# Count building with eight PSUM banks in turn and the fp8 casts on ScalarE, and Chebyshev terms made in groups of seven blocks

## The diff under test

In the count building the bank of a piece is now (row * 13 + piece) mod 8 instead of piece mod 8; for that `pair_tables` puts row * 13 + piece in the table of bank offsets, and TensorE is given eight free banks ahead instead of five. The cast to fp8 moves from GpSimd to ScalarE, which now evacuates a piece, clears the piece before and casts the new one, in this order.

In the Chebyshev passes VectorE waits for seven strips and then makes their seven blocks of the term with one instruction for each step (two for the sum over the three parts). The seven results of a group lie in four PSUM banks, and the other four serve the next group. At the start of a pass TensorE multiplies the first 42 blocks of three strips before it waits for the last seven blocks of the term. The f32 path for large counts changes in the same way. Buffers, table bounds and the rest of the program stay.

```diff
@@ -725,12 +725,12 @@
                 step(v.tensor_scalar(packed[:, 0, :], packed[:, 0, :], float(NT - 1), None, ALU.min))
                 step(v.tensor_scalar(packed[:, 3, :], jj[:, :], float(4 * P), None, ALU.mult))
                 step(v.tensor_scalar(jm[:, :], jj[:, :], float(JB - 1), None, ALU.min))
+                step(v.scalar_tensor_tensor(jm[:, :], got[:, :, 2 * JB:LOAD].rearrange("p b o -> p (b o)"), float(JB),
+                                            jm[:, :], ALU.mult, ALU.add))
                 step(v.tensor_copy(j_i[:, :], jm[:, :]))
                 step(v.tensor_scalar(j_i[:, :], j_i[:, :], 7, 9, ALU.bitwise_and, ALU.logical_shift_left))
                 step(v.tensor_copy(packed[:, 1, :], j_i[:, :]))
-                step(v.tensor_scalar(jm[:, :], jm[:, :], 1.0, None, ALU.add))
-                step(v.scalar_tensor_tensor(packed[:, 2, :], got[:, :, 2 * JB:LOAD].rearrange("p b o -> p (b o)"), float(JB),
-                                            jm[:, :], ALU.mult, ALU.add))
+                step(v.tensor_scalar(packed[:, 2, :], jm[:, :], 1.0, None, ALU.add))
                 dve.sem_inc(s_tab, 1)
                 dve.wait_ge(s_mat, 4)
                 step(v.tensor_copy(turned[0:KB, :], ps[0:KB, 0:P]))
@@ -851,13 +851,15 @@
                             mm = nc.tensor.matmul(acc[:, bass.ds(at[v % 2 * CHUNK + u], BANK)], at_src[:, v, u, :],
                                                   at_dst[:, v, u, :], start=False, stop=True, skip_group_check=True)
                         mm.then_inc(s_pair, 1)
-                pe.wait_ge(s_free, NB * JB + 5)
+                pe.wait_ge(s_free, NB * JB + 8)
                 pe.wait_ge(s_over1, 1)
                 nc.tensor.matmul(acc[0:1, 0:1], over1[:, :], ones1[:, :], start=True, stop=True).then_inc(s_overp, 1)
 
             @block.scalar
             def _(act):
-                act.sem_inc(s_free, 5)
+                act.sem_inc(s_free, 8)
+                act.sem_inc(s_strips[0], 16)
+                act.sem_inc(s_strips[1], 16)
 
                 def save_strips(i, s0, half, n):
 
@@ -865,13 +867,24 @@
                     act.dma_start(strips8.rearrange("j p c -> p j c")[:, :, bass.ds(s0 * P, n * P)],
                                   narrow[:, half, :, 0:n * P].bitcast(U8)).then_inc(s_strips[half], 16)
 
-                def bank(b):
-                    return acc[:, (b % 8) * BANK:(b % 8) * BANK + width(b)]
-
-                def clear(n, b):
+                def bank(row, b):
+                    at = (row * JB + b) % 8 * BANK
+                    return acc[:, at:at + width(b)]
+
+                def clear(n, row, b):
 
                     act.wait_ge(s_evac, n)
-                    nc.scalar.activation(bank(b), none[:, 0:width(b)], ACT.Copy).then_inc(s_free, 1)
+                    nc.scalar.activation(bank(row, b), none[:, 0:width(b)], ACT.Copy).then_inc(s_free, 1)
+
+                def cast(i, s, half, r, b, n):
+
+                    if r == 0 and b == 0:
+                        wait_alone(act, s_strips[half], i * 16 + 16, passed_act)
+                    wait_alone(act, s_evac, n, passed_act)
+                    k = width(b) // P
+                    nc.scalar.activation(narrow[:, half, 4 * b:4 * b + k, r * P:(r + 1) * P],
+                                         wide[:, b * BANK:b * BANK + k * P].rearrange("p (j c) -> p j c", c=P), ACT.Copy,
+                                         saturate=False).then_inc(s_cast, 1)
 
                 def body(i, s, half, r, sends):
                     at = values(nc, mybir.EngineType.Activation, tabs[64:65, bass.ds(s * H16, JB)], NCH + HOTS)
@@ -882,13 +895,14 @@
                             if b == lo:
                                 wait_alone(act, s_kept[q], s * 16 + 16, passed_act)
                         w = width(b)
-                        nc.scalar.activation(wide[:, b * BANK:b * BANK + w], bank(b), ACT.Copy,
+                        nc.scalar.activation(wide[:, b * BANK:b * BANK + w], bank(half * ROWS + r, b), ACT.Copy,
                                              accum_out=part[:, bass.ds(s, 1), b:b + 1].rearrange("p o b -> p (o b)")
                                              ).then_inc(s_evac, 1)
                         if b > 0:
-                            clear(s * JB + b, b - 1)
+                            clear(s * JB + b, half * ROWS + r, b - 1)
                         elif not isinstance(s, int) or s > 0:
-                            clear(s * JB, JB - 1)
+                            clear(s * JB, half * ROWS + r - 1, JB - 1)
+                        cast(i, s, half, r, b, s * JB + b + 1)
                         for q, (lo, hi) in enumerate(QUARTERS):
                             if b == hi - 1:
                                 act.wait_ge(s_evac, s * JB + b + 1)
@@ -902,7 +916,7 @@
                 act.sem_inc(s_cast, JB)
                 act.wait_ge(s_none, 1)
                 rows_of(act, body)
-                clear(NB * JB, JB - 1)
+                clear(NB * JB, 0, JB - 1)
                 save_strips(None, NB - 1, 0, 1)
                 for q in range(len(QUARTERS)):
                     act.wait_ge(s_kept[q], 16 * (NB + 1))
@@ -916,19 +930,7 @@
                 pool.iota(real[:, :], pattern=[[0, 1]], base=0, channel_multiplier=1,
                           allow_small_or_imprecise_dtypes=True).then_inc(s_const, 1)
                 pool.memset(none[:, :], 0.0).then_inc(s_none, 1)
-                pool.sem_inc(s_strips[0], 16)
-                pool.sem_inc(s_strips[1], 16)
-
-                def body(i, s, half, r, sends):
-                    for b in range(JB):
-                        wait_alone(pool, s_evac, s * JB + b + 1, passed_pool)
-                        if r == 0 and b == 0:
-                            wait_alone(pool, s_strips[half], i * 16 + 16, passed_pool)
-                        n = width(b) // P
-                        nc.gpsimd.tensor_copy(narrow[:, half, 4 * b:4 * b + n, r * P:(r + 1) * P],
-                                              wide[:, b * BANK:b * BANK + n * P].rearrange("p (j c) -> p j c", c=P), saturate=False
-                                              ).then_inc(s_cast, 1)
-                rows_of(pool, body)
+
 
@@ -1036,10 +1038,13 @@
         parts = sb("parts", [P, 2, NB, W3], BF16, c4)
         cbuf = sb("cbuf", [P, U, NP], FP8, c4)
         y = sb("y", [P, U, D], F32, c4)
+        ys = sb("ys", [P, U, D], F32, c4)
         scaled = sb("scaled", [P, 2, NB, D], F32, c4)
         none = sb("none", [P, W3 - D], BF16, c4)
         r = sb("r", [P, U, D], F32, c4)
-        acc = [c4.enter_context(nc.psum_tensor(f"acc{u}", [P, 512], F32)) for u in range(U)]
+        acc = c4.enter_context(nc.psum_tensor("acc", [P, 2, 4, 512], F32))
+        NGR = NB // U
+        EARLY, FIRST = NB - U, 3
         s_c = [sem(f"s_c{u}") for u in range(U)]
         s_wide, s_none = sem("s_wide"), sem("s_none")
         wide = cbuf[:, :, :].rearrange("p u c -> p (u c)").bitcast(F32)[:, 0:NP]
@@ -1047,7 +1052,11 @@
         s_strip, s_accfree, s_parts, s_term = sem("s_strip"), sem("s_accfree"), sem("s_parts"), sem("s_term")
         s_kept = [sem("s_kept0"), sem("s_kept1")]
         s_prep4, s_root, s_root_in = sem("s_prep4"), sem("s_root"), sem("s_root_in")
-        s_y, s_v, s_hi, s_r, s_mid = sem("s_y"), sem("s_v"), sem("s_hi"), sem("s_r"), sem("s_mid")
+        s_y, s_ys, s_v, s_hi, s_r, s_mid = sem("s_y"), sem("s_ys"), sem("s_v"), sem("s_hi"), sem("s_r"), sem("s_mid")
+
+        def of_strip(p, u, lo, hi):
+            return acc[:, p, u % 4, u // 4 * W3 + lo:u // 4 * W3 + hi]
+
         pack2 = RecordsOfLayer2(nc, sb, c4, "c", sem, edges2, AT_CHEB, 0, IN_CHEB)
         with nc.Block() as block:
             @block.sync
@@ -1103,38 +1112,50 @@
 
             @block.tensor
             def _(pe):
-                def strip(slot, n_div, n, u):
-                    pe.wait_ge(s_c[u], 16 * (n_div + 1))
-                    wait_alone(pe, s_accfree, n + 1, passed_pe)
+                def strip(slot, gi, p, u, some):
+                    for s in some:
+                        mm = nc.tensor.matmul(of_strip(p, u, 0, W3), cbuf[:, u, s * P:(s + 1) * P],
+                                              parts[:, slot, s, :], start=(s == 0), stop=(s == NB - 1))
+                    return mm
+
+                def wide_strip(slot, n, p, u):
+                    wait_alone(pe, s_wide, 16 * (n + 1), passed_pe)
+                    nc.tensor.matmul(of_strip(p, u, D, W3), parts[:, slot, 0, 0:P], none[:, :], start=True, stop=True)
                     for s in range(NB):
-                        mm = nc.tensor.matmul(acc[u][:, 0:W3], cbuf[:, u, s * P:(s + 1) * P],
-                                              parts[:, slot, s, :], start=(s == 0), stop=(s == NB - 1))
-                    mm.then_inc(s_strip, 1)
-
-                def wide_strip(slot, n, u):
-                    wait_alone(pe, s_wide, 16 * (n + 1), passed_pe)
```

(116 more changed lines are left out.)

## The computation

```python
def lhat(v):
    return segment_sum(w[:, None] * v[src], dst, num_segments=N) + diag_w * v
tx = lhat(node_emb)
out = tx_prev @ weights[0] + tx @ weights[1]
for k in range(2, K):                       # K = 16
    tx_new = 2.0 * lhat(tx) - tx_prev
    out = out + tx_new @ weights[k]
    tx_prev, tx = (tx, tx_new)
```

## The kernel as it stood

| | before |
|---|---|
| time, median of 3 | 11640.25 us |
| profiled execution, time | 11637.53 us |
| profiled execution, span | 11635.8 us |
| PE busy | 8517.8 us (73%) |
| PEld busy | 7118.4 us (61%) |
| DVE busy | 6381.4 us (55%) |
| ACT busy | 2428.0 us (21%) |
| POOL busy | 6835.6 us (59%) |
| HBM read, written | 878.67 MB, 306.90 MB |

### One profiled run, no edit

The page is one execution under the profiler, slowest core; times in us unless marked ns, Lnnn a source line. Parts: engine busy times, 40 slices in busy tenths (PEclk is TensorE's granted clock), DMA queues, the critical chain, the costliest instruction groups (busy, mean ns, idle before and its releaser), DMA issues. The chain is left out here.

```text
span 11635.8 us, 254859 instructions
## 1 busy us (share of the span) xinstructions
PE 8517.8 (73%) x67760; PEld 7118.4 (61%) x67762; DVE 6381.4 (55%) x25763; ACT 2428.0 (21%) x7376; POOL 6835.6 (59%) x7283
## 2 busy tenths in 40 slices
PE   5888888845555589999999879999997633333336
PEld 4666666611111189999999768888886433333336
DVE  8444444467778755555555156666665244444442
ACT  1333333324444400000000022222222000000000
POOL 2777777722222266676675147777774377777750
PEclk9999999976666699999999555555555555555557
DMA  4111111134444389898888222222222111111123
GB/s 165 32 32 32 32 32 32 32 104 148 149 147 142 121 238 264 265 265 263 266 265 262 83 49 51 51 51 51 51 51 36 37 21 21 21 21 21 21 40 116
DMA packets 916068, 1187.16 MB, mean 102 GB/s; under 512 B 547134, under 2 KB 735407, under 8 KB 909055
## 3 DMA queue, kind: packets, MB, share of 16 engines
q1 hardware_dynamic: 380818, 806.04, 23.2%
q0 software_dynamic: 211744, 150.26, 7.6%
q10 hardware_dynamic: 323406, 229.86, 6.7%
HBM read 878.67 MB, written 306.90 MB: 102 GB/s over the span
## 5 line engine op out<-in xcount | busy, mean ns | idle before, releaser
L1110 PE MATMUL acc<-parts,cbuf 128*128 128x144 bf16 x36015 | 2262.9, 227 | 73.0 <-DVE parts L1198 47.4
L1110 PEld LDWEIGHTS acc<-parts,cbuf 128*128 128x128 fp8e4 x36015 | 2260.6, 98 | 75.2 <-issue 75.2
L300 POOL DMA_INDIRECT sorted<-record_s,row_s x1616 | 1638.1, 1014 | 704.6 <-issue 701.9
L2217 POOL DMA_INDIRECT sorted<-record2c,row2c x1616 | 1553.3, 961 | 684.4 <-issue 526.2
L1376 POOL DMA_INDIRECT got<-u_table,ring x1668 | 1582.3, 949 | 516.0 <-issue 395.9
L1376 POOL DMA_INDIRECT got<-r_table,ring x1668 | 1582.1, 948 | 512.0 <-issue 474.3
L1752 PE MATMUL sum<-got,onehot 128*128 128x48 f32 x3336 | 801.0, 415 | 1311.6 <-issue 966.2
L1752 PEld LDWEIGHTS sum<-got,onehot 128*128 128x128 f32 x3336 | 742.8, 328 | 1369.8 <-issue 1007.1
L851 PE MATMUL acc_b<-at_dst,at_src 128*128 128x512 bf16 x2272 | 886.5, 552 | 782.1 <-DVE at_dst L955 318.5
L928 POOL CAST narrow_b<-wide_b 128x512 fp8e4<-128x512 f32 (+1 forms) x637 | 418.0, 658 | 1255.3 <-ACT wide_b L885 1253.0
L851 PEld LDWEIGHTS acc_b<-at_dst,at_src 128*128 128x128 bf16 x2272 | 279.7, 123 | 1389.3 <-issue 1356.2
(11 more groups left out here) (317 smaller groups left out, 13752.8 us busy)
## 6 DMA issues: line engine op xcount, KB each, us to landing
cbuf<-strips SPq DMA_DIRECT2D x784, 784.0 KB
counts<-wide_b ACTq DMA_DIRECT2D x98, 768.0 KB, 3.3
counts<-wide_b ACTq DMA_DIRECT2D x49, 1024.0 KB
strips<-narrow_b ACTq DMA_DIRECT2D x12, 3136.0 KB, 14.6
sorted<-fill_s SPq DMA_DIRECT2D x53, 688.0 KB
rec_b<-sorted SPq DMA_DIRECT2D x106, 344.0 KB
rec<-sorted SPq DMA_DIRECT2D x421, 86.0 KB
record_s<-in_attr ACTq DMA_DIRECT2D x404, 80.0 KB, 2.5
```

What stands on the lines that cost most here:

```text
L300: pool.indirect_dma_start(out=sorted1, out_offset=bass.IndirectOffsetOnAxis(ap=row[:, u, j:j + 1].bitcast(U32), axis=0), in_=record[:, u, ...
L1110: mm = nc.tensor.matmul(acc[u][:, 0:W3], cbuf[:, u, s * P:(s + 1) * P], parts[:, slot, s, :], start=(s == 0), stop=(s == NB - 1))
L2217: pool.indirect_dma_start(out=self.out, out_offset=bass.IndirectOffsetOnAxis(ap=self.row[:, b, t:t + 1].bitcast(U32), axis=0), in_=self.re ...
```

## On the chip

The edit hardly moved the run time (-0.17%).

The changed kernel takes 11623.88 us (median of 20 runs, 11614.25 to 11632.2) against 11643.31 us for the kernel before in runs beside it. The ratio is 0.9983, with a 95% interval of 0.9977 to 0.9989: faster by 19 us or 0.17%, where 332 us had been forecast; a gain within 0.2% had been given a chance of 0.03. The profiled execution has a span of 11621.3 us.

A forecast was written before the change was run, and what follows sets the result against it. The prediction took VectorE to pace the count building and a saturated TensorE the Chebyshev passes, in one serial program. Savings of 290 + 42 = 332 us gave 11640 - 332 = 11308 us, predicted as 11310 us, range 11190 to 11430 us.

The forecast's parts named there:

- VectorE sets the pace, and its idle time can be won back: Count building: VectorE paces the 1662 us stage, and its 328.7 us of idle time is part of 509 us regainable at most.
- GpSimd's casts stretch the marks by 180 us: Count building: GpSimd's casts lengthen VectorE's marks by 58 + 21 ns for 2272 tiles, 180 us, gone with the change.
- Eight banks absorb TensorE's waits for cleared banks: Count building: TensorE's 268.3 us of waits for cleared banks reach VectorE as idle time; eight banks should absorb most.
- ScalarE gets heavier and comes near the pace: Count building: evacuation, clear and cast take 1.7 us for each of 637 banks, 1090 us, nearing the new 1370 us pace.
- The way named to the other side: Count building: ScalarE becomes the limit at 2.4 us a bank, stage 1730 us, kernel 11670 us; slower had chance 0.03.
- The Chebyshev passes give 42 us: Chebyshev passes: the early 42 blocks of three strips cover TensorE's 14 waits for parts, 47.4 us, saving 42 us.

## Afterwards

### Why the prediction was wrong: the limit of the stage was a sequencer, not an engine

**The main cause.** The forecast of 11310 us took 290 of its 332 us from the count building, and that stage did not move: 1662.1 us before, 1667.5 us after. It is paced by VectorE's instruction sequencer (the part that loads registers, waits for semaphores and hands the engine its instructions), which reads eight tile numbers into registers for each pair of chunks (284 loads, 731 us in all) and then issues two marks a tile with an address from a register each (705 us). The change touches neither. With each load made twice and both copies used, the kernel took 12123.6 us, 500 us more, and the loads' own time had grown by 488 us; with the loads left out, so that the marks followed a fixed pattern, the stage fell by 164 us in the changed kernel and by 124 us in the kernel before. The build change alone, with the old Chebyshev passes, was 1.0002 times the kernel before (0.9992 to 1.0011).

**VectorE sets the pace, and its idle time can be won back.** This step failed. It had the right engine and the wrong half of it. Of 328.7 us of idle time before the marks, the view of groups put 231.8 us down to "issue", that is, to nothing that another engine did, and the forecast took them as time to be won back. In fact the sequencer stood still for semaphores for 3.7 us in the whole stage. The idle time with "issue" beside it was time in which the sequencer was late, and the work taken off the engine turned into more of it.

**GpSimd's casts stretch the marks by 180 us.** Right as a saving of busy time, worthless as a saving of time. In the kernel before, the 128x128 marks that overlap a cast in time take 467 ns on average (603 of them), and the other 1669 take 245 ns and never over 257. With the casts on ScalarE the two marks went from 965.4 + 691.3 = 1656.7 us to 922.9 + 564.3 = 1487.2 us, 170 us less, the stretched marks of up to 854 ns vanished, and the idle time before them rose from 343.4 to 532.2 us, 189 us more.

**Eight banks absorb TensorE's waits for cleared banks.** The rows of these waits went from 268.3 to 137.1 us and their longest from 14.8 to 5.1 us, as forecast in direction, but they overstate them: TensorE's sequencer was held by that semaphore for 59 us before and not at all after. TensorE then waited longer for marks (294.7 to 446.1 us), since the marks came no sooner. With VectorE's loads left out of both kernels the change was worth 35 us in this stage (1538.5 against 1503.1 us), not 290: in the changed kernel TensorE's sequencer, with loads of ten values that take 911 us, is then the next limit, and it waited for semaphores for 1.1 us of 1503.

**ScalarE gets heavier and comes near the pace.** The cast was estimated at about 0.57 us and takes 0.597 us. Its busy time in the stage came to 1019 us, where the forecast had 1090. ScalarE was not the limit: its sequencer still stood waiting for TensorE's matmuls for 489 us of the stage. The way named to the other side, 2.4 us a bank and 11670 us, did not come about.

**The Chebyshev passes give 42 us.** The mechanism was right. The 14 waits for parts, 47.4 us, vanished, so three strips of the first 42 blocks do cover VectorE's chain of a group, which takes 5.3 us at the median. But the stage won only 17 us (2310.3 to 2293.1). The term left out was a cost of the loop over longer code: the body of the outer loop now holds two passes with three copies of a group each, and each of the six jumps back over it takes 3.8 to 5.0 us, stalling TensorE for 25.3 us in all. Behind each stall the granted clock fell from 1.00 to 0.50, and 229 matmuls came every 120 instead of 62.5 ns, 13 us more. The kernel before had this too, but behind only four of its 14 waits (128 matmuls, 7 us). With the loop written out the six stalls and the slow matmuls behind them vanished, the stage took 2252.7 us, 58 us less than before, and the kernel 0.995 times the time before (0.9933 to 0.9967).

The Trainium skill, page "Runtime: NRT & Kernel Launch", section "Instruction fetch mechanics", says that a load of registers costs about 200 ns for each register even in bulk; the page describes such loads as coming from HBM. The loads of the count building, from a table of 16-bit numbers in SBUF, are near that: at least 1.82 us for eight, 228 ns each, and 2.38 us for ten, 238 ns each. But loads of four 32-bit numbers from another SBUF table take 0.34 us in the same trace, 85 ns each, so the figure does not hold for every load here. The same section says that a taken branch whose target is not among the instructions held near the sequencer has to wait until it is fetched. The jumps of 3.8 to 5.0 us here, against at most 0.21 us for the same loop's branch in the kernel before, agree with that. By the first of these the loads' part of the pace could be estimated from the program's text: 284 loads of eight at 200 ns are an estimate of 454 us from that page, where the shortest of the trace give 284 x 1.82 = 517 us and all of them 731 us.

What stays open: the two traces add up to 12 us of gain in the two stages, while the profiled executions differ by 14.5 us and the medians by 19 us. The count building of the changed kernel took from 1661.0 to 1667.7 us in four traces of the same code, with 725 to 732 us of loads, so some microseconds move without a change; what moves them was not tried. Nor was it tried why a load of eight 16-bit numbers takes 228 ns for each and one of four 32-bit numbers 85 ns.

### What to carry to other kernels

Before a saving on an engine's work is counted, look whether its sequencer has slack: add up the register loads and the issue of instructions with register addresses in that stage, and see whether its waits for semaphores are longer than nothing. If they are not, shorter instructions buy idle time. Leaving the loads out won 124 to 164 us here; fewer values in a load, a table of wider numbers, or fewer instructions with register addresses were not tried. When a change makes a loop's body on TensorE much longer, count a stall of some microseconds for each jump back, and write the loop out where the passes are few; and when a cost is doubled for a test, see in the trace that it was.

### What the runs showed of the hardware

- A register load from a table of 16-bit numbers in SBUF takes 0.23 to 0.24 us for each value at the least: 1.82 us for eight on VectorE, 2.38 us for ten on TensorE, 2.96 us for 13 on ScalarE. A load of four 32-bit numbers took 0.34 us on VectorE and 0.33 us on TensorE, under 0.09 us for each.
- In the changed kernel the 67 loads of VectorE that overlap no load of TensorE or ScalarE have a median of 1.83 us, the 217 others 2.67 us. That the loads stretch each other is not shown by this: with VectorE's loads left out the median of TensorE's rose, from 2.45 to 2.66 us.
- Around a store of 3136 KB issued on ScalarE's queue the loads took far longer, for example 12.3 us on ScalarE, 10.2 us on TensorE and 7.7 us on VectorE at 3102 to 3107 us in the changed kernel. The 15 loads of VectorE over 4 us all start between 1 us before and 10 us after the issue of one of the twelve stores; they make 100 of the 731 us. That they are held up by this store was seen in time only, and not tried.
- Behind all six stalls of the changed kernel's Chebyshev passes the granted clock fell from 1.00 to 0.50, and matmuls of 144 columns came every 120 instead of 62.5 ns. Behind the 14 waits of 3.5 to 4.0 us it fell four times in the kernel before and eight times with the build change alone.
- A jump back over some 2000 matmuls and their weight loads cost 3.8 to 5.0 us of TensorE's sequencer, 25.8 us for the six, of which 25.3 us reached the matmuls.
